# Bias rows added to the residual tiles by accumulating DMAs instead of GpSimd tensor additions

### Which function is being tuned?

```python
# layer 0: grouped convolution + context, then base linear + top-2 mixture of LoRA experts
x = x + _L0_ffn_ref(_L0_cond_ref(x, cond_128, ...), W_base, b_base, ...)   # base = c @ W_base.T + b_base
# layer 1: attention-mixed channel kernel, then base linear + thresholded mixture of LoRA experts
x = x + _L1_ffn_ref(_L1_cond_ref(x, cond_128, ...), W_base, b_base, ...)   # base = c @ W_base.T + b_base
```

### Which lines change?

The eight GpSimd tensor additions are replaced by eight DMAs, issued from GpSimd, that read the bias row from HBM (replicated over the partitions) and add it to `res` on the way. The two loads of `brow` and their tiles and semaphores are gone. VectorE now waits for the DMA of its own tile.

```diff
@@ sync engine
             load_conv(2, 0)
             load_conv(2, 1)
-            sp.dma_start(brow[0][:, :], b_l0.partition_broadcast(P)).then_inc(s_brow[0], 16)
             load_x(0)
...
             load_x(2)
-            sp.dma_start(brow[1][:, :], b_l1.partition_broadcast(P)).then_inc(s_brow[1], 16)
             load_x(3)
@@ GpSimd
-            pool.wait_ge(s_brow[0], 16)
             for t in range(TILES):
                 pool.wait_ge(s_x[t], 16)
-                nc.gpsimd.tensor_tensor(res[:, t, :], res[:, t, :], brow[0][:, :], ALU.add).then_inc(s_xb, 1)
+                pool.dma_start(res[:, t, :], b_l0.partition_broadcast(P), accum_op=ALU.add).then_inc(s_xb[t], 16)

             pool.wait_ge(s_mlp_act, 5)
             nc.gpsimd.affine_select(out=diag[:, :, :], in_=brow8[:, :].unsqueeze(1).broadcast_to([NB, NB, CH]),
                                     compare_op=ALU.is_equal, fill=0.0, base=0, pattern=[[-1, NB], [0, CH]],
                                     channel_multiplier=1).then_inc(s_diag, 1)

-            pool.wait_ge(s_brow[1], 16)
             for t in range(TILES):
                 pool.wait_ge(s_x1, t + 1)
                 pool.wait_ge(s_x1h, t + 1)
                 pool.wait_ge(s_x1l, t + 1)
-                nc.gpsimd.tensor_tensor(res[:, t, :], res[:, t, :], brow[1][:, :], ALU.add).then_inc(s_x1b, 1)
+                pool.dma_start(res[:, t, :], b_l1.partition_broadcast(P), accum_op=ALU.add).then_inc(s_x1b[t], 16)
@@ VectorE
             def add_x(t):
                 dve.wait_ge(s_acc, 2 * t + 2)
-                dve.wait_ge(s_xb, t + 1)
+                dve.wait_ge(s_xb[t], 16)
...
             def add_x1(n):
                 t = tile_of(n)
-                dve.wait_ge(s_x1b, t + 1)
+                dve.wait_ge(s_x1b[t], 16)
```

More of the change, by code:

```diff
@@ L123, in adaln_ffn @@
         tie = sb("tie", [P, EXP, EXP])
-        brow = [sb(f"brow{i}", [P, L]) for i in range(2)]
         bthr = sb("bthr", [P, 1])
@@ L163, in adaln_ffn @@
         s_kern = sem("s_kern")
-        s_brow = [sem(f"s_brow{i}") for i in range(2)]
         s_bthr = sem("s_bthr")
@@ L206, in adaln_ffn @@
         s_acc = sem("s_acc")
-        s_xb = sem("s_xb")
+        s_xb = [sem(f"s_xb{t}") for t in range(TILES)]
         s_x1 = sem("s_x1")
@@ L210, in adaln_ffn @@
         s_x1l = sem("s_x1l")
-        s_x1b = sem("s_x1b")
+        s_x1b = [sem(f"s_x1b{t}") for t in range(TILES)]
         s_o = sem("s_o")
```

### What does the profiler show before the change?

How to read it: one execution, slowest core, us unless ns; L and a number is a source line. 1 busy time by engine, 2 the same in 40 slices (tenths; PEclk the granted TensorE clock), 3 DMA queues, 4 the chain that set the end, 5 groups by cost and what they waited for, 6 DMA issues and landing times.

```text
span 150.9 us, 2471 instructions; the slowest of 8 cores (147.8 to 150.9 us)
## 1 busy us (share of the span) xinstructions
PE 134.7 (89%) x983; PEld 79.2 (52%) x983; DVE 99.6 (66%) x178; ACT 50.8 (34%) x84; POOL 37.2 (25%) x35
## 2 busy tenths in 40 slices
PE   6649998699997996389999969999999999999993
PEld 1549553256853642085464625564655465555553
DVE  0435986987887799899779986966536061626112
ACT  3338766740662800341249067040103010301000
POOL 2007887006070599146006000050000000000000
PEclk9999999999999999559999999999999999999999
DMA  3999999999999854000030000000300030003011
GB/s 88 197 289 326 328 320 315 275 311 328 327 320 267 287 196 158 0 0 0 7 139 0 0 0 0 4 0 0 136 8 0 0 139 4 2 0 139 0 74 70
DMA packets 6523, 19.07 MB, mean 126 GB/s; under 512 B 832, under 2 KB 1088, under 8 KB 6512
## 3 DMA queue, kind: packets, MB, share of 16 engines
q1 hardware_dynamic: 6336, 18.70, 38.4%
q0 software_dynamic: 176, 0.21, 0.8%
HBM read 16.81 MB, written 2.10 MB: 125 GB/s over the span
## 4 chain that ended last, share of the span: by engine, by line
PE 59%; DVE 20%; DMA 10%; issue 4%; ACT 4%; SPq 1%; DVEq 0%; ACTq 0%
PE acc L795 36%; PE mix L850 7%; PE acc L820 6%; DVE w L505 6%; DMA stage<-w_l_dram 6%; PE gat L789 5%; DMA toep<-conv_w_dram 5%; DVE xp L515 4%; DVE al L547 3%; PE mix L867 3%; DVE aggl L505 2%; DVE act L532 1%; ACT ah L382 1%; ACT w L367 1%; DVE x1l L629 1%
## 5 line engine op out<-in xcount | busy, mean ns | idle before, releaser
L795 PE MATMUL acc<-w,ah 128*128 128x512 f16 (+2 forms) x272 | 68.7, 367 | 0.0
L795 PE MATMUL acc<-w,al 128*128 128x512 f16 (+2 forms) x136 | 40.5, 369 | 0.0
L795 PEld LDWEIGHTS acc<-w,ah 128*128 128x128 f16 x272 | 24.5, 98 | 21.4 <-issue 0.8
L505 DVE SCALAR_TENSOR_TENSOR w<-stage,w 128x1160 f16<-128x1160 f32 (+1 forms) x16 | 23.8, 1501 | 2.2 <-ACT w L367 2.2
L367 ACT ACTIVATE w<-stage 128x1160 f16<-128x1160 f32 (+1 forms) x16 | 18.4, 1166 | 4.5 <-DMA stage<-w_l_dram 4.4
L850 PE MATMUL mix<-band,xp 128*128 128x128 f16 x192 | 14.5, 248 | 5.8 <-ACT aggb L434 3.3
L795 PEld LDWEIGHTS acc<-w,al 128*128 128x128 f16 x136 | 12.7, 98 | 12.8
L382 ACT ACTIVATE ah<-act 128x512 f16<-128x512 f32 x16 | 9.4, 628 | 28.3 <-DVE act L538 22.2
L361 POOL TENSOR_TENSOR res<-res,brow 128x1024 f32<-128x1024 f32 x4 | 11.3, 2830 | 30.4 <-DVE x1l L629 30.4
L789 PE MATMUL gat<-w,ah 128*128 128x136 f16 (+1 forms) x128 | 16.5, 223 | 2.3 <-DVE w L505 1.2
L850 PEld LDWEIGHTS mix<-band,xp 128*128 128x128 f16 x192 | 14.0, 114 | 6.9 <-issue 4.1
(11 more groups left out here) (110 smaller groups left out, 135.7 us busy)
## 6 DMA issues: line engine op xcount, KB each, us to landing
stage<-w_l_dram SPq DMA_DIRECT2D x8, 580.5 KB, 15.1
stage<-w_l_dram SPq DMA_DIRECT2D x8, 580.0 KB, 11.2
xc<-x_conv_dram SPq DMA_DIRECT2D x8, 258.0 KB, 8.8
res<-x_dram SPq DMA_DIRECT2D x4, 512.0 KB, 17.2
out_dram<-res SPq DMA_DIRECT2D x7, 256.0 KB, 2.2
stage<-lora_b_dram SPq DMA_DIRECT2D x2, 512.0 KB, 6.8
brow<-b_l_dram SPq DMA_DIRECT2D x2, 512.0 KB, 15.1
toep<-conv_w_dram SPq DMA_DIRECT2D x2, 256.0 KB, 5.1
```

What stands on the lines that cost most here:

```text
L505: return nc.vector.scalar_tensor_tensor(out=dst, in0=full, scalar=scale, in1=high, op0=ALU.mult, op1=ALU.subtract).then_inc(done, 1)
L795: nc.tensor.matmul(sums(n, c0, c1), operand(n, a, k), w[:, k, b, c0:c1], start=(k == 0 and i == 0), stop=False)
```

### How long did it take before?

| what | value |
|---|---|
| time, median of 3 | 155.22 us (154.95 to 166.41) |
| span of the profiled execution, slowest core | 150.9 us |
| spans of the 8 cores | 147.8 to 150.9 us |
| busy: PE / DVE / ACT / POOL | 134.7 / 99.6 / 50.8 / 37.2 us |
| chain that ended last | PE 59%, DVE 20%, DMA 10%, issue 4%, ACT 4% |
| plain additions on GpSimd | 4 of 11.5 us together (layer 0), 4 of 11.3 us (layer 1) |
| DMA in the core's span | 19.07 MB, mean 126 GB/s; 265 to 331 GB/s up to 56 us |

### Did it help?

New time over old: 0.9563, so faster.

The kernel after took 147.70 us (median; 146.84 to 148.01). Its time over that of the kernel before is 0.9563, with a 95% interval of 0.9494 to 0.9632: about 4.4% faster (the two medians alone would give 0.952, inside that interval). The times and ratios of this document are medians of fast runs: in others, the 166.41 us of the kernel before among them, the cores of one die or both run at a lower clock and the time is some per cent longer. The slowest core of the profiled execution spans 146.0 us, against 150.9 us before; its eight cores span 143.2 to 146.0 us.

What follows compares the result with a forecast made beforehand. Between 36 and 66 us the prediction took VectorE, slowed by GpSimd's additions, to be on the chain that ends last, with TensorE waiting. 155.2 - 7.5 (gain) + 3 (stall) gave about 150.8 us, range 146.5 to 156.0.

Steps and rivals of the forecast that it cites:

- the diagonal begin up to 2.5 us earlier: GpSimd's build of the diagonal, for which TensorE idled 1.35 us: without additions queued ahead it can start up to 2.5 us earlier.
- the stall: VectorE's first residual addition, at 38.5 us, waits for an accumulating transfer landing near 43.5 or 44: about 5 us, minus 3 net.
- such overlaps near 43 and 80 us: Places near 43 and 80 us where GpSimd additions similarly overlap VectorE work: 1 to 2 us of gain.
- The gain term: Additions off GpSimd: 4.6 us TensorE idle, about 1.4 us reduced clock, 1 to 2 us similar overlaps; about 7.5 us.
- the pair near 36 us: VectorE's xp pair at 36.2 us, 2.40 us, taken as running with GpSimd idle.
- the excess near 50 to 61 us: VectorE pairs beside two bias additions beginning at 50.9 take 4.80 and 6.22 us: about 5.6 us excess, delaying TensorE's row.
- The late x tiles: Layer 0 and 1 bias traffic, 2 MB rather than 1 MB, may delay the last x tile, which GpSimd's diagonal build awaits.
- The sum: Whole kernel: 155.2 - 7.5 + 3, so about 150.8 us.

### Why was the prediction right, and where it was not?

**The main cause.** The change is worth 4.4% because GpSimd's tensor additions slowed the VectorE operations beside them, and VectorE was what TensorE waited for near 60 us on the cores that set the time. Two pairs of VectorE operations between 50 and 62 us show it, which make the low halves of two weight pieces and of two parts of the convolution's input: they took 4.80 and 6.22 us in the kernel before and 2.75 and 1.30 us in the changed one. With eight additions on unused tiles added to the changed kernel they took 5.66 and 6.86 us, and the kernel 160.6 us; the same places filled with memsets, which read nothing, left the pairs at 2.75 and 1.30 us and gave 152.4 us (above the 147.7 us of the changed kernel because the memsets held up the diagonal, for which TensorE then waited 2.26 us). The Trainium skill says this on its page "SBUF — State Buffer", section "Who interferes with whom": a VectorE instruction with two SBUF inputs contends with a GpSimd instruction that reads SBUF, and not with one that only writes it. Both halves agree with these runs: 5.66 and 6.86 us beside additions, 2.75 and 1.30 us beside memsets. An addition with one input in PSUM kept its 1.28 us beside the same GpSimd addition that stretched the next operation, with both inputs in SBUF, from 1.22 to 1.97 us.

**A second share of the gain.** GpSimd's additions also stood in its queue ahead of the diagonal. On four of the eight cores of the kernel before (147.8 to 149.0 us) this was the only wait of TensorE near 60 us, 2.1 to 2.2 us; on the slowest it was 1.35 us, ahead of 3.27 us for the row that VectorE delayed. The forecast had the diagonal begin up to 2.5 us earlier. In the changed kernel it began at 58.20 instead of 57.50 us, as the stall had delayed the row that it is made from, and TensorE, delayed as well, did not wait for it; with no bias at all it began at 55.47 us.

**Where the time left the trace.** The spans of the two profiled executions (slowest cores) differ by 4.9 us, and three terms make it up: the convolution matmuls begin at 62.86 instead of 64.85 us (2.0), take 2.68 instead of 4.14 us on the chain because TensorE's clock has not fallen (1.5), and the 1.41 us that TensorE waited at 90 us for VectorE's low half of the expert operand are gone (1.4; for such overlaps near 43 and 80 us the forecast had counted 1 to 2).

**The gain term (7.5 us) fits the profiled executions and is low for the times.** With every bias addition and every bias transfer left out, the span fell from 150.9 to 143.3 us: 7.6 us. The ratio of the times, 0.9391 (0.9286 to 0.9495), is worth 9.5 us of 155.22 (7.8 to 11.1).

**One reading under it was wrong.** The prediction took the pair near 36 us that makes the low half of the convolution's input (`xp`), 2.40 us, as undisturbed. GpSimd's first addition was running beside it in the kernel before:

```profile
35.06 2.34 POOL L349 TENSOR_TENSOR res<-res,brow 128x1024 f32<-128x1024 f32 x1 [9.60 <-DMA res<-x_dram]
```

Undisturbed the pair takes 1.30 us, so the excess near 50 to 61 us was 6.97 us, not 5.6 us. This did not move the sum, since the gain was capped by TensorE's idle time and clock, not counted from VectorE's excess.

**The stall was right in place, and in size but for a little.** Forecast: the first accumulating transfer lands near 43.5 or 44 us and VectorE stalls about 5 us, minus 3 us in the end. Measured: issued at 32.65 us, it landed 11.73 us later, at 44.4 us; VectorE stood 6.39 us. The x tile came about 1 us earlier than forecast and the transfer took about 1 us longer, so the landing fits better than its parts. And the changed kernel is 2.7 us of span longer than the one without any bias (146.0 against 143.3 us). Part of the stall was absorbed, as forecast (3.7 us of 6.39, against 2 of 5): VectorE's weight split starts 3.2 us later than before (53.70 against 50.54 us), not 6.4 us. What the forecast did not have is how the stall reaches TensorE: 1.90 us idle at 45 us, and then twelve matmuls that take 4.38 us at a mean granted clock of 0.79 between 44 and 52 us. The clock has two levels, 1.2 and 2.4 GHz; at 0.50 it is the lower one, as between 62 and 66 us of the kernel before, behind an idle stretch of 3.27 us. The change has exchanged one such stretch for a shorter one.

**The late x tiles were a real danger, but not here.** The forecast named them as what might hold up the diagonal. In the changed kernel GpSimd waited 2.46 us for ScalarE's bias row and not for x. Yet the danger explains what became of the attempt to remove the stall. With the four transfers of layer 0 aimed at unused tiles and no longer waited for, four cores spanned 141.5 to 142.6 us, as with no bias at all (140.6 to 143.3 us), and the other four up to 149.3 us. On the slowest the fourth x tile came at 57.5 us, the diagonal took 2.39 instead of 0.66 us because VectorE had begun a multiplication of two SBUF tiles, TensorE waited 4.46 us for it, and its clock fell to 0.50. With the first addition alone back on GpSimd the slowest core (148.7 us) waited 2.6 us for the diagonal behind a late x tile, and the fastest spanned 140.9 us; there the stall was not gone either, but 3.13 us. The two kernels took 151.5 and 150.3 us, against 147.7 us with the whole stall. So the stall costs 2.7 us where the diagonal is in time, and taking it away, in whole or in half, gained nothing.

**The sum mixed a time with spans.** The forecast of 150.8 us is 3.1 us above the measured 147.7 us although its terms fit the profiled executions. The sum began at the measured 155.22 us and subtracted differences of one core's span. In the times the gain was 9.5 us and not 7.5, which is 2 us of the 3.1. The profiled executions of both kernels account for 4.9 us; the measured ratio is worth 6.8 us of 155.22 (1 minus 0.9563). Other executions of the kernel before have slowest cores of 151.7 to 153.3 us, against 150.9 us in the one profiled, so its trace stood at the short end. What makes some of its cores longer was not tried.

### What carries over to other kernels?

Before moving work off GpSimd, compare the duration of each VectorE operation that has two SBUF inputs with and without a GpSimd operation beside it in the timeline, and check that the stretch taken as undisturbed has none (the prediction took 2.40 us for what is 1.30 us); the difference is what the move can give, up to the idle time and reduced clock of the engine that waits for VectorE. An accumulating DMA takes the addition off the compute engines, but puts 8 to 12 us of latency, while the queues are full, in front of whatever reads the tile: use it where the reader comes late (layer 1 here, 2.7% for four of them, with no stall) and not where it is next in an in-order queue. And the order behind a removed stall needs looking at first: an engine that comes 3 us earlier may only reach the next late input, and pay for the idle stretch again in clock.

### What did the runs show of the hardware?

- An accumulating DMA of 512 KB landed 7.7 to 11.7 us after its issue while the 16 DMA engines were 74 to 100% busy, and 5.0 to 5.2 us when only the four of layer 1 were left. Its issue shows as 0.86 us of GpSimd, against 0.5 to 0.6 us for its plain transfers, which are smaller (0.2 to 133 KB); the next GpSimd instruction starts 0.54 to 0.61 us after it.
- This traffic costs DMA time beyond its bytes: GpSimd's queue, nearly all of it accumulating, moved 4.40 MB in 15.9% of the engines' time (3.6% per MB), SyncE's plain loads and stores 17.65 MB in 37.2% (2.1% per MB), so about 1.7 times as much for a byte. Whether the adding or the queue costs this is not shown: in the kernel before, GpSimd's queue carried only small plain transfers, 0.21 MB in 0.8%, which is no cheaper for a byte.
- The contention works in both directions: the diagonal's build, an `affine_select` that reads an 8x512 tile, took 0.66 us alone and 2.39 us beside a VectorE multiplication with two SBUF inputs, which kept its 2.28 us.
- A short operation can lose as much as a long one: with the unused additions in place, a VectorE comparison of 128x64 elements took 3.09 instead of 0.22 us and ended at 35.53 us, as the GpSimd addition beside it did at 35.44 us.
